# Adding the second expert stage's rows straight to the output, and moving the issue of the first stage's row tiles to ScalarE

## The diff under test

The first stage: SyncE issues row tiles 0 and 1, the first pair of weights, row tiles 2 to 11 and then the other weights. Row tile n from 12 on is issued by ScalarE's queue at the head of its step n - 8; it waits until VectorE has made the hidden rows of tile n - 12 and GpSimd its target.

The second stage: `last_phase` and the buffer `y1` are gone, and the table's last column holds the token. SyncE stores the residual `xs` (4096 x 1 KB) to the output in one DMA, behind all table entries and the second gather, ahead of the weights of expert 1. GpSimd adds each tile's 128 rows to the output with an indirect DMA that computes an addition (`add_rows`). The first waits for that store, each other one until the one before has landed. Rows of padding have target numbers from 8192 on, past the output's last row, and are left out by a bounds check.

```diff
                 if table is not None:
-                    link(v.tensor_copy(pay[:, :, :, last], rowid[:]))
+                    link(v.tensor_copy(pay[:, :, :, last], bcast(tokid[:], k_n)))
...
+        AHEAD = 8
...
                 def row_tile(n):
-                    if n >= XR:
-                        sp.wait_ge(s_y[(n - XR) % YR], (n - XR) // YR * 16 + 16)
                     sp.dma_start(xg[:, n % XR, :], by_slot[n * P:(n + 1) * P, :]).then_inc(s_xg[n % XR], 16)
                 if sorted_rows:
                     row_tile(0)
                     row_tile(1)
-                    for n in range(e_n):
-                        if n:
-                            sp.wait_ge(s_w, 32 * n)
+                    load(sp, 0, s_w)
+                    for n in range(2, XR):
+                        row_tile(n)
+                    for n in range(1, e_n):
+                        sp.wait_ge(s_w, 32 * n)
                         load(sp, n, s_w)
-                        if 2 + n < XR:
-                            row_tile(2 + n)
-                    for n in range(XR, nt):
-                        row_tile(n)
+                    sp.wait_ge(s_w, 32 * e_n)
                     return
...
                         for t in range(U, nt, U):
                             sp.dma_start(tab[:, t:t + U, :], entries[:, t:t + U, :]).then_inc(s_rest, 16)
+                        if adds:
+                            sp.wait_ge(s_rest, (nt // U - 1) * 16)
+                            sp.wait_ge(s_xg[1], 16)
+                            sp.dma_start(tokens(y_dram, 0, T), xs[:]).then_inc(s_first, 16)
...
+                def add_rows(n):
+                    pool.wait_ge(s_yk, n + 1)
+                    if n == 0:
+                        pool.wait_ge(s_first, 16)
+                    else:
+                        pool.wait_ge(s_y[(n - 1) % YR], (n - 1) // YR * 16 + 16)
+                    pool.indirect_dma_start(y_dram, bass.IndirectOffsetOnAxis(row_of(n), 0), y[:, n % YR, :], None,
+                                            bounds_check=S - 1, oob_is_err=False,
+                                            compute_op=ALU.add).then_inc(s_y[n % YR], 16)
...
                     if n >= LAG:
-                        scatter(n - LAG)
+                        (add_rows if adds else scatter)(n - LAG)
...
+                def next_rows(n):
+                    act.wait_ge(s_hid, n - XR + 1)
+                    act.wait_ge(s_target, n - XR + 1)
+                    act.dma_start(xg[:, n % XR, :], by_slot[n * P:(n + 1) * P, :]).then_inc(s_xg[n % XR], 16)
+
                 def step(s):
+                    if sorted_rows and XR <= s.n + AHEAD < nt:
+                        next_rows(s.n + AHEAD)
...
-def last_phase(nc, sem, xs, y_dram, out):
...
-                expert_phase(nc, own, "e1_", k, rows, table1, None, etab1, wup, wdn, E1, F1, NT1, y1, load)
-        with Semaphores(nc, sem) as own:
-            last_phase(nc, own, xs, y1, out)
+                expert_phase(nc, own, "e1_", k, rows, table1, None, etab1, wup, wdn, E1, F1, NT1, out, load, xs)
```

More of the change, by code:

```diff
@@ L1146, in expert_loads, with expert_phase @@
     return load
-def expert_phase(nc, sem, tag, k, rows, table, by_slot, etab, wup, wdown, e_n, f, nt, y_dram, load):
+def expert_phase(nc, sem, tag, k, rows, table, by_slot, etab, wup, wdown, e_n, f, nt, y_dram, load, xs=None):
     ctx = ExitStack()
@@ L1159, in expert_phase @@
         sorted_rows = by_slot is not None
+        adds = xs is not None
+        s_first = sem(f"{tag}stream_stored")
         U, XR, LAG, YR = 12, 12 if sorted_rows else 6, 3 if sorted_rows else 7, 6 if sorted_rows else 4
+        AHEAD = 8
         tab = None if sorted_rows else sb("tab", [P, nt, PAY], I32)
@@ L1708, in program @@
     by_slot0, table1 = dram("rows_by_slot0", (NT0 * P, RW)), dram("table1", (NT1 * P, PAY), I32)
-    y0, y1 = dram("y_rows0", (SPARE + S * K0, D)), dram("y_rows1", (S * K1 + NT1 * P, D))
+    y0 = dram("y_rows0", (SPARE + S * K0, D))
     row = lambda ap: ap.partition_broadcast(P)
```

## The computation

```python
h1 = jnp.einsum('bsd,efd->bsef', x, W1)
h2 = jnp.einsum('bsd,efd->bsef', x, W2)
hidden = jax.nn.silu(h1) * h2
expert_out = jnp.einsum('bsef,edf->bsed', hidden, W3)
gating = jnp.einsum('bsk,bske->bse', topk_probs, onehot)
return jnp.einsum('bse,bsed->bsd', gating, expert_out)
```

## Baseline

| | before |
|---|---|
| median of three runs | 2573.85 us |
| lowest and highest run | 2573.74, 2578.97 us |
| the profiled execution | 2577.95 us |
| its span, first to last instruction | 2576.2 us |
| granted TensorE clock, mean | 0.931 |
| PE, DVE, ACT, POOL busy | 85%, 63%, 45%, 54% |

### Profiler output for the unedited kernel

How to read it: one execution, slowest core, us unless ns; L and a number is a source line. 1 busy time by engine, 2 the same in 40 slices (tenths; PEclk the granted TensorE clock), 3 DMA queues, 4 the chain that set the end, 5 groups by cost and what they waited for, 6 DMA issues and landing times. The chain is left out here.

```text
span 2576.2 us, 40315 instructions
## 1 busy us (share of the span) xinstructions
PE 2183.2 (85%) x12164; PEld 1577.1 (61%) x12164; DVE 1611.1 (63%) x3418; ACT 1168.1 (45%) x2637; POOL 1402.5 (54%) x1300
## 2 busy tenths in 40 slices
PE   4049999999999999999997699968674879999991
PEld 2027777777777777777775488744431556666661
DVE  4978888888888888888884355549641432222223
ACT  2037777777777777777773122210221431111110
POOL 0316777777777777777775366646266013333320
PEclk9569999999999999999999899989886889999996
DMA  8734544545454454545443555557300044111115
GB/s 284 259 103 119 162 139 140 152 137 154 131 161 137 141 151 140 154 131 161 135 144 97 152 153 151 150 165 226 128 1 1 1 121 142 47 46 46 46 39 204
DMA packets 196622, 331.68 MB, mean 129 GB/s; under 512 B 60096, under 2 KB 132160, under 8 KB 196160
## 3 DMA queue, kind: packets, MB, share of 16 engines
q1 hardware_dynamic: 159664, 242.71, 32.5%
q0 software_dynamic: 22016, 54.79, 6.6%
q10 hardware_dynamic: 14736, 31.61, 3.4%
HBM read 245.02 MB, written 83.85 MB: 128 GB/s over the span
## 5 line engine op out<-in xcount | busy, mean ns | idle before, releaser
L945 DVE SCALAR_TENSOR_TENSOR m_cv<-m_hp,conv,m_cv 128x256 f32<-128x256 f32 x864 | 416.7, 482 | 112.2 <-ACT m_cv L844 91.0
L1316 PE MATMUL e_u<-wup,e_xgT 128*128 x1152 | 426.5, 503 | 7.1 <-DVE e_xgT L1274 4.6
L1258 ACT ACTIVATE e_sil<-e_u 128x128 f32<-128x128 f32 (+1 forms) x216 | 82.9, 384 | 579.7 <-PE e_u L1316 564.3
L1033 PE MATMUL m_hp<-xnT,wpj 128*128 128x259 f32 x1152 | 307.8, 391 | 27.7 <-PEq L144 25.6
L771 POOL TENSOR_TENSOR m_er<-m_er,m_cT 128x1024 f32<-128x1024 f32 x128 | 301.8, 2358 | 46.5 <-DVE m_ar L952 46.5
L882 ACT ACTIVATE m_ar<-m_ar,m_ta 128x128 f32<-128x128 f32 x1024 | 318.8, 390 | 0.8
L1316 PEld LDWEIGHTS e_u<-wup,e_xgT 128*128 128x128 f32 x1152 | 204.4, 192 | 135.9 <-issue 117.3
L1041 PE MATMUL m_gp<-xnT,wpj 128*128 128x256 f32 x1024 | 268.7, 384 | 11.2 <-ACT m_gT L862 11.2
L1033 PEld LDWEIGHTS m_hp<-xnT,wpj 128*128 128x128 f32 x1152 | 216.5, 194 | 89.3 <-issue 48.2
L1092 PE MATMUL m_out<-wo,m_gT 128*128 128x256 f32 x1024 | 242.9, 380 | 0.0
L778 POOL TENSOR_TENSOR m_hdd<-m_hdt,m_tb 128x512 f32<-128x512 f32 x128 | 130.8, 1041 | 193.9 <-DVE m_hdt L960 193.9
(11 more groups left out here) (244 smaller groups left out, 3933.6 us busy)
## 6 DMA issues: line engine op xcount, KB each, us to landing
m_ar<-acum_rows_dram SPq DMA_DIRECT2D x512, 128.0 KB
m_er<-eacum_rows_dram SPq DMA_DIRECT2D x128, 512.0 KB
rows_by_slot<-blank_rows ACTq DMA_DIRECT2D x1, 18576.0 KB, 78.6
e_xg<-rows_by_slot SPq DMA_DIRECT2D x144, 129.0 KB
m_xrow<-xn_rows SPq DMA_DIRECT2D x32, 512.0 KB
j_yg<-y_rows SPq DMA_DIRECT2D x32, 512.0 KB, 4.3
xn_rows<-n_xn SPq DMA_DIRECT2D x16, 512.0 KB, 3.6
wup<-in_w SPq DMA_DIRECT2D x8, 1024.0 KB
```

The source lines that it names most:

```text
L945: v_.scalar_tensor_tensor(o, hp[n % 2][:, j:j + BLK], conv[:, c, j:j + 1], o, ALU.mult, ALU.add).then_inc(tapped.sem, 1)
L1033: ins = mm(hp[n % 2][:, 0:PW], w_proj[:, kd, col:col + P], xpad[:, kd, ds(i * BLK, PW)], start=kd == 0, stop=kd == KD - 1)
L1316: ins = nc.tensor.matmul(u_ps[a.slot(2)][b][:, 0:width], xgT[:, a.slot(2), c, :], wup[:, c, ds(e * (2 * f) + b * width, width)], start=c = ...
```

## Forecast, written ahead of the run

PE starved for row tiles early in the first expert stage, set the second's 5.82 us step, and the last phase stood uncovered. Gains 34 + 39.4 = 73.4 us from the median 2573.85 gave 2500.5 us, range 2491 to 2536.

## Measured

The edit saved 2.7% of the run time.

The changed kernel took 2509.63 us, median of 8 runs (2503.64 to 2514.03), beside 2579.31 us (2573.74 to 2582.48) of the kernel before on the same chips: ratio 0.9733 [0.9719, 0.9748], some 69 us. The profiled execution took 2503.09 us; its span is 2501.4 us, 74.8 us less than before.

A forecast was written before the change was run, and what follows sets the result against it.

The forecast's parts named there:

- Part 1: First expert stage: row tiles 2 to 11 sent early, 132 moved to ScalarE's queue; 143 scatter steps lose 34 us.
- the empty stretch: Start of first expert stage: PE waits 17.7 us for a row tile, transfer engines 0.48 busy; the issue is missing, not bandwidth.
- The price of ACT's issue: First expert stage: each of 132 row-tile issues on ScalarE takes 0.39 us, hidden; upper end 1.83 us.
- the gap: ScalarE's idle 1.29 us between one tile's second activation and the next tile's first, claimed to hide the row-tile issue.
- Part 2: Last phase removed, its sums done by adding scatters in the second expert stage; gain 39.4 us.
- the landing of an add: Second expert stage: time L from an add's issue to its landing, taken as 4.0 us, between 2.5 and 6.1.
- The chain as the bound: Rival, second expert stage: each add's wait for the previous landing sets the pace; slower above L 6.45 us; chance 0.10.
- its cover: Second expert stage: adds may run under three steps of 5.82 us, 17 us, late at no cost.
- Part 1 giving nothing: Rival, first expert stage: row tiles only wait for shared engines, or ScalarE issues exceed 1.5 us; 2534.5 to 2571 us; chance 0.07.
- A collision of store, weights and first adds: Rival, second expert stage: these collide and PE waits 10 to 25 us; 2510 to 2525 us; chance 0.07.
- the forecast's own case: Whole kernel: an add's issue to landing takes 2.5 to 5.5 us; 2493 to 2507 us; chance 0.72.
- the case in between: Second expert stage: an add's issue to landing takes 5.5 to 6.45 us; 2505 to 2570 us; chance 0.04.

The follow-up runs named there:

- the run of part 1 alone: Kernel before with only the first stage's row-tile change: tiles 2 to 11 ahead of the second weight pair, later ones on ScalarE; 2543.27 us, 0.9861 of before.
- the run with two adds: Changed kernel with a second adding scatter, of zeros to the same rows, chained behind each of the 72 adds; 2766.57 us in its one run.
- the run of part 2 alone: Changed kernel with the first expert stage's row tiles issued by SyncE as in the kernel before; 2539.34 us, 0.9851 of before.
- the chain without the addition: Changed kernel with the chained scatters writing their rows instead of adding them; 2504.96 us, 0.9696 of the kernel before.

## Looking back

### Why the forecast held, and where its steps did not

**Part 1, 34 us forecast, 34.2 found.** The reading of the empty stretch held: PE starved while the transfer engines were busy only about half of the time. One detail of it was wrong: a row tile went out with each of the first ten pairs of weights, not with 15. Behind tile 11 come six pairs alone, and the long wait of 17.7 us lies there (the kernel before, SyncE's last row tile ahead of them):
```profile
1427.61 0.43 SPq L1190 DMA_DIRECT2D e_xg<-rows_by_slot  x1
```
The price of ACT's issue held as well, 0.33 us for the 0.39 forecast; ACT's timeline in the changed kernel:
```profile
1500.27 0.28 ACT L1279 ACTIVATE e_sil<-e_u 128x128 f32<-128x128 f32 x1 [1.30 <-PE e_u L1337]
1500.44 0.33 ACTq L1270 DMA_DIRECT2D e_xg<-rows_by_slot  x1
1500.44 0.27 ACT L1284 ACTIVATE e_hidT<-e_h_ps 128x128 f32<-128x128 f32 x1
1502.01 0.28 ACT L1279 ACTIVATE e_sil<-e_u 128x128 f32<-128x128 f32 x1 [1.29 <-PE e_u L1337]
```
It is issued beside the activation ahead of the gap, not in the gap as I had put it, and the gap of the earlier trace rows is left whole. Its two waits are on the tile twelve before, not eleven; that it is four tiles old holds. What moved was the weights. SyncE's timeline has eleven pairs between these two rows, the first and the last included:
```profile
1403.08 0.55 SPq L1144 DMA_DIRECT2D wup<-in_w  x1
...
1447.09 0.55 SPq L1144 DMA_DIRECT2D wup<-in_w  x1
```
Ten steps of 4.4 us, where I had counted on the 3.4 of the earlier trace rows; they still ran ahead of the 16 us that PE needs for an expert, so it cost nothing. The Trainium skill, "DMA: Bandwidth & Descriptors", section "Issuing engines are not separate DMA queues", says that all issuers' transfers share the 16 engines and that another issuer saves only issue time, usually little beside the transfer. The slower weights agree with the sharing; that the saving is little does not hold here, where the issue stood behind a queue of waits: 36 us in the run of part 1 alone. The 34.2 us belong to one pair of executions: of seven runs with part 1 five took 250.9 to 251.4 us between the scatters, two 255.1 and 255.3, which is 30 us less than before.

**Part 2, 39.4 us forecast, 39.4 found, with terms that missed and offset each other.** I took the landing of an add as 4.0 us and POOL's way to the next as 0.3, 4.3 a step. At the end of the stage the last step is 3.60 + 0.83 = 4.43, the one ahead of it 2.69 + 0.83 = 3.52. So the estimate of a load's trip added to a plain scatter was too long for these landings; the last nine that show in the run with two adds, with no gather beside them, took 2.70 to 2.73. With a gather between two adds it fits better: the quiet step of 4.72 us leaves 3.89 for the landing. Why the landing ahead of the last add is longer, 3.60 us here and 4.00 in the run of part 2 alone, stays open. The 0.3 was the idle time ahead of a scatter that came straight behind another one, not the way from a landing, which is 0.83; the chain without the addition shows the longer way as well. By the Trainium skill's rule of two reads for one write ("Collectives: The Full Stack", section "The bandwidth ceiling: the fold count and why AG ≠ RS ≠ AR") I worked out an estimate of 3.0 us: the two landings lie on both sides of it, and against the plain write's 2.08 the addition costs 0.6 and 1.5 us. I had also counted 0.98 us of POOL for the issue; it is 1.57, inside the landing that the chain waits for, so it did not add to the step. That the sum came out at 39.4 is luck: the two last steps took 7.95 us where I had 8.6, but the add ahead of them came 0.5 us later than I had it, and the end 0.2 further behind the last add. In three other runs the same stage took 442.1 to 443.9 us from first gather to end.

The rest held in the main. The store landed in 14.4 us, forecast 15; its row of the DMA issues (count, KB, us to landing):
```profile
out<-xs SPq DMA_DIRECT2D x1, 4096.0 KB, 14.4
```
The adds fell behind under the weight traffic: tile 1 to tile 2 took 9.35 us, longer than my 6 to 7, and tile 7's add came 76.9 us after the first gather, about 11 later than in before; the first seven steps took 7.07 us each. I had said 12 in nine tiles; in three other runs with the store in the same place the delay was 7.1 to 8.2 us at most. From there the quiet step, 4.72 us (2144.77 to 2149.49), is under PE's 5.82 and makes the delay good. The end lies 8.5 us behind the last add, forecast 8.3.

**The rivals.** The chain as the bound needed a step of 5.82 us; it was 3.5 to 4.7 in quiet, beside the weights the chain did fall behind, under its cover, and the run with two adds shows the form that it would have had. Part 1 giving nothing fell with the run of part 1 alone. A collision of store, weights and first adds did come, in the adds' steps, but stopped short of PE.

**The level.** The median, 2509.63 us, is 9.1 us above the forecast of 2500.5. It lies in the stated range, which the rivals had widened, but 2.6 us above the 2507 at which the forecast's own case ended; by the time alone the case in between (L from 5.5 us on) would fit as well, and it is the landings in quiet that speak against that. Of the 9.1 us, 5.5 are the level: before has a median of 2579.31 us over eight runs, and I had built on 2573.85 over three. The other 3.7 are the gain: 69.7 us between the medians, where I forecast 73.4. The two profiled executions gave 74.8, but that of the changed kernel was its fastest, so that parts agree with the forecast to 0.2 us is in part luck. The same code's executions spread over 9 to 10 us, 0.4%, so the 0.2% that I named as what can be told was too fine. Why the first stage takes from 251 to 255 us in the same code stays open.

### What to carry to other kernels

A transfer that stands behind waits in one engine's queue is late however idle the transfer engines are; look for a consumer that starves beside a DMA share near a half, and move the issue to an engine whose idle gap holds it. A last phase that only sums results can go into the stage ahead of it as accumulating scatters, even one at a time, so long as one step of the chain is shorter than the step that the stage already has; what comes back is the chain's last steps. Sending ten tiles ahead within the same queue gave nothing here; an order that puts the later tiles between the weights was not tried.

### What was unexpected of the hardware

An adding indirect scatter of 128 rows of 1 KB holds POOL for 1.57 us instead of 1.01, and it goes out in 96 packets more than the plain one. Ahead of each add stand 0.72 us that the chain calls issue, and as much ahead of the plain writes; the kernel before's scatters, without a bounds check, started 0.28 us after VectorE's copy of their rows (its row 2519.21 + 0.42 us, the scatter at 2519.91). The second wait is not what takes the time: in the run with two adds the second add of a tile waits for one thing only, and it has 0.72 us of issue ahead of it too (landing 2749.80, start 2750.57), while the first stage's scatters in before have two waits and start 0.27 us after the copy (1687.44 to 1687.71). That leaves the bounds check as the likely cause; it is not shown, as no run has the same chain without one. The one store of 4 MB held SyncE's next issue for 8 us:
```profile
2070.20 0.38 SPq L1216 DMA_DIRECT2D out<-xs  x1
2070.62 8.08 SPq L1144 DMA_DIRECT2D wup<-in_w  x1
```
Expert 1's weights were not yet needed, so that cost nothing here.
